# Four engines' step orders rewritten in an adaLN retention and Hadamard-FFN block

## The diff under test

`ORDERS` is written anew for TensorE (PE), VectorE (DVE), ScalarE (ACT) and GpSimd (POOL). The list of SyncE stays as it was and moves to the end of the table. Each list has the same steps as before; no instruction, buffer or wait inside a step is touched. The diff is cut to the first part of each list and to the last rows of PE; units 3 to 7 are reordered in the same way.

```diff
     "PE": steps(
-        "0:cols 0:ht 0:qk 0:vg 0:qkt 0:vg.1 0:rows 0:sc 1:ht 0:cols.1 0:st 0:o 1:qk 0:o.1 1:vg 0:had 0:st.1 "
-        "0:had.1 0:had.2 0:had.3 0:yt 0:had.4 0:had.5 0:proj 1:vg.1 1:qkt 1:st 0:had.6 0:had.7 0:h2t 2:ht 1:sc "
-        "0:up 1:o 1:o.1 2:vg 2:qk 0:up.1 2:vg.1 1:yt 0:down 2:qkt 1:proj 2:st 3:ht 0:up.2 0:up.3 1:h2t 3:qk "
...
-        "7:qkt 7:st 7:vg.1 5:down.1 6:h2t 5:up.3 7:sc 6:up 7:o 7:o.1 5:down.2 5:down.3 6:up.1 7:yt 6:down 7:proj "
+        "0:cols 0:ht 0:qk 0:vg 0:qkt 0:vg.1 0:cols.1 0:sc 1:ht 0:st 0:rows 0:o 0:st.1 1:vg 0:o.1 0:had 0:had.1 "
+        "1:qk 1:vg.1 0:yt 0:had.2 0:had.3 0:proj 2:ht 0:had.4 1:qkt 0:had.5 0:had.6 0:had.7 1:st 0:h2t 2:vg 2:qk "
+        "1:sc 0:up 1:o 1:o.1 2:qkt 2:vg.1 0:up.1 2:st 3:ht 1:yt 0:down 2:st.1 1:proj 0:up.2 3:qk 3:vg 1:h2t "
...
+        "5:up.2 5:down 5:down.1 6:h2t 5:up.3 7:sc 6:up 7:o 7:o.1 5:down.2 5:down.3 6:up.1 7:yt 6:down 7:proj "
         "6:up.2 6:up.3 7:h2t 6:down.1 6:down.2 7:up 7:up.1 6:down.3 7:up.2 7:down 7:up.3 7:down.1 7:down.2 "
         "7:down.3"),
     "DVE": steps(
-        "0:stats 0:norm 0:cols 0:wqk 0:hlo 1:stats 0:rope 1:norm 0:vlo 0:qklo 0:qb 0:vlo.1 0:rows 0:sc 0:sc.1 "
-        "0:cols.1 0:plo 0:st 1:hlo 0:plo.1 0:o 0:w2r 0:w2r.1 0:ss 0:o.1 1:rope 0:ss.1 0:y 0:w13 0:wo 0:y.1 0:st.1 "
-        "2:stats 1:vlo 0:ytlo 3:stats 0:w2 0:proj 1:qklo 2:norm 0:norm2 1:vlo.1 0:w2.1 1:st 0:w13.1 0:h2lo 0:w2.2 "
...
+        "0:stats 0:norm 0:cols 0:wqk 0:hlo 1:stats 0:rope 1:norm 0:vlo 0:qklo 0:qb 0:vlo.1 0:cols.1 0:w2r 0:sc "
+        "0:sc.1 0:st 0:plo 2:stats 1:hlo 0:plo.1 0:w2r.1 0:o 0:rows 0:ss 1:vlo 0:o.1 0:wo 0:ss.1 0:y 0:st.1 "
+        "3:stats 0:y.1 1:rope 1:vlo.1 0:ytlo 0:w2 2:norm 0:w13 0:proj 1:qklo 0:w2.1 0:norm2 2:hlo 0:w2.2 1:st "
...
     "ACT": steps(
-        "0:wqk 0:h 0:wvg 0:vg 0:kspl 0:qkt 0:qb 0:vg.1 0:w13 0:w2r 1:h 0:sc 0:sc.1 0:wo 0:st 0:o 0:w2r.1 0:hadr "
-        "0:ss 0:o.1 0:ss.1 0:w13.1 0:w2 1:vg 0:yt 0:st.1 0:w2.1 0:w2.2 0:w13.2 1:kspl 1:qkt 1:vg.1 0:h2 2:h 1:st "
...
+        "0:wqk 0:h 0:wvg 0:vg 0:qkt 0:qb 0:w2r 0:hadr 0:vg.1 0:w2r.1 0:kspl 0:sc 1:h 0:sc.1 0:w13 0:o 0:st 0:ss "
+        "1:vg 0:wo 0:o.1 0:ss.1 0:st.1 1:vg.1 0:yt 0:w2 1:kspl 0:w13.1 0:w2.1 1:qkt 2:h 0:w2.2 0:h2 0:w13.2 1:st "
...
     "POOL": steps(
-        "0:stats 0:wvg 1:stats 0:rope 0:w2r 0:w2r.1 0:kspl 0:st 0:ss 0:ss.1 0:st.1 2:stats 1:rope 1:kspl 0:proj "
-        "1:st 3:stats 1:ss 1:ss.1 0:hid 2:rope 2:kspl 0:hid.1 1:proj 2:st 0:hid.2 4:stats 3:rope 0:hid.3 2:ss "
...
+        "0:stats 0:wvg 1:stats 0:rope 0:w2r 0:w2r.1 0:kspl 0:st 0:ss 0:ss.1 2:stats 1:rope 1:kspl 3:stats 0:proj "
+        "0:st.1 4:stats 2:rope 1:st 2:kspl 1:ss 1:ss.1 0:hid 1:proj 0:hid.1 2:st 3:rope 0:hid.2 0:hid.3 2:ss "
...
```

More of the change, by code:

```diff
@@ L51 @@
 ORDERS = {
-    "SP": steps(
-        "0:rows 1:qb 2:qb 3:qb 4:qb 5:qb 0:out 1:out 6:qb 7:qb 2:out 3:out 4:out 5:out 6:out 7:out"),
     "PE": steps(
[10 rows of a table removed]
[10 rows of a table added]
         "6:up.2 6:up.3 7:h2t 6:down.1 6:down.2 7:up 7:up.1 6:down.3 7:up.2 7:down 7:up.3 7:down.1 7:down.2 "
@@ L67 @@
     "DVE": steps(
[16 rows of a table removed]
-    "ACT": steps(
[12 rows of a table removed]
-    "POOL": steps(
[7 rows of a table removed]
[16 rows of a table added]
+    "ACT": steps(
[12 rows of a table added]
+    "POOL": steps(
[7 rows of a table added]
+    "SP": steps(
+        "0:rows 1:qb 2:qb 3:qb 4:qb 5:qb 0:out 1:out 6:qb 7:qb 2:out 3:out 4:out 5:out 6:out 7:out"),
 }
```

## The program it belongs to

```python
mod = (_silu(L0_c) @ L0_wmod).reshape(4, 6, 1, -1)
sa, ca, ga, sb, cb, gb = (mod[:, i] for i in range(6))
ga = (2 * (ga >= 0) - 1) * jnp.maximum(jnp.abs(ga), 0.25)     # the same for gb
h = _layernorm(x) * (1 + ca) + sa
q, k = _rope(h @ Wq.T), _rope(h @ Wk.T)          # 4 heads of 32
v = h @ Wv.T                                     # 4 heads of 64
# for each chunk of tokens, with decays gamma of each head:
attn = jnp.einsum('bhid,bhjd->bhij', qi, ki) * dmask[None]
o_intra = jnp.einsum('bhij,bhjv->bhiv', attn, vi)
o_inter = jnp.einsum('bhid,bhdv->bhiv', qi, S) * g_in[None, :, :, None]
S_new = S * g_C[...] + jnp.einsum('bhjd,bhjv->bhdv', ki * g_k[...], vi)
o = o * jax.lax.rsqrt(jnp.mean(o * o, axis=-1, keepdims=True) + EPS) * gnorm_w
x = x + ga * ((o.reshape(b, n, H * dv) * jax.nn.silu(h @ Wg.T)) @ Wo.T)
h = _layernorm(x) * (1 + cb) + sb
x = x + gb * (fwht(jax.nn.silu(h @ W1.T) * (h @ W3.T)) @ W2.T)
```

## The kernel as it stood

| | before |
|---|---|
| median of 3 runs | 268.91 us (268.58 to 270.48) |
| span of the profiled execution | 274.3 us |
| mean granted TensorE clock in it | 0.967 |
| TensorE matmul busy | 262.1 us, 96% |
| VectorE busy | 171.8 us, 63% |
| GpSimd busy | 137.6 us, 50% |
| ScalarE busy | 122.1 us, 45% |

### Profiler output for the unedited kernel

How to read it: one execution, slowest core, us unless ns; L and a number is a source line. 1 busy time by engine, 2 the same in 40 slices (tenths; PEclk the granted TensorE clock), 3 DMA queues, 4 the chain that set the end, 5 groups by cost and what they waited for, 6 DMA issues and landing times.

```text
span 274.3 us, 5156 instructions
## 1 busy us (share of the span) xinstructions
PE 262.1 (96%) x1970; PEld 249.2 (91%) x1970; DVE 171.8 (63%) x347; ACT 122.1 (45%) x249; POOL 137.6 (50%) x159
## 2 busy tenths in 40 slices
PE   8987999979999999999999999999999999999993
PEld 7955998779999989999999999999999999999993
DVE  3369576989977757766658465844656567762322
ACT  2435634465463433634346624533463355324320
POOL 2184153437424981595125881692259527631731
PEclk9997559999999999999999999999999999999999
DMA  5999400100010001000100004001000031000111
GB/s 162 368 389 337 153 0 1 22 20 2 0 36 6 0 4 38 2 0 4 38 0 2 0 2 115 4 0 30 11 4 0 0 90 65 2 0 2 38 39 41
DMA packets 11584, 13.91 MB, mean 51 GB/s; under 512 B 1188, under 2 KB 9892, under 8 KB 11304
## 3 DMA queue, kind: packets, MB, share of 16 engines
q1 hardware_dynamic: 11560, 13.58, 15.4%
HBM read 9.64 MB, written 2.11 MB: 43 GB/s over the span
## 4 chain that ended last, share of the span: by engine, by line
PE 79%; POOL 9%; DVE 6%; DMA 2%; issue 1%; ACT 1%; SPq 1%; DVEq 0%; ACTq 0%
PE pu L329 29%; PE pacc L329 13%; PE pa L329 7%; PE pheads L329 6%; PE pb L329 5%; PE pheads L434 3%; PE pheads L458 3%; PE pstate L356 2%; PE pheads L336 2%; POOL rso L850 2%; PE pheads L460 2%; POOL hid_lo L890 2%; PE pstate L329 2%; DVE qb L617 1%; DMA wmod_sb<-wmod 1%
## 5 line engine op out<-in xcount | busy, mean ns | idle before, releaser
L329 PE MATMUL pu<-h_hi,w_hi 128*128 128x256 f32 x256 | 73.5, 287 | 0.0
L329 PE MATMUL pu<-h_lo,w_hi 128*128 128x256 f32 x256 | 72.4, 283 | 0.0
L329 PE MATMUL pu<-h_hi,w_lo 128*128 128x256 f32 x256 | 72.4, 283 | 0.0
L890 POOL TENSOR_TENSOR hid_lo<-hid,hid_hi 128x512 fp32r<-128x512 f32 x31 | 42.2, 1363 | 37.2 <-ACT hid_hi L837 37.2
L329 PEld LDWEIGHTS pu<-h_hi,w_hi 128*128 128x128 f32 x256 | 49.0, 191 | 0.6
L329 PEld LDWEIGHTS pu<-h_lo,w_hi 128*128 128x128 f32 x256 | 49.0, 192 | 0.1
L329 PEld LDWEIGHTS pu<-h_hi,w_lo 128*128 128x128 f32 x256 | 49.0, 191 | 0.0
L329 PE MATMUL pacc<-w_hi,hid_hi 128*128 128x256 f32 x120 | 35.1, 293 | 0.1
L687 DVE TENSOR_TENSOR hid<-silu,pu 128x512 f32<-128x512 f32 x32 | 21.8, 681 | 21.0 <-PE pu L329 13.8
L329 PE MATMUL pacc<-w_hi,hid_lo 128*128 128x256 f32 x120 | 33.9, 283 | 0.0
L329 PE MATMUL pacc<-w_lo,hid_hi 128*128 128x256 f32 x120 | 33.9, 282 | 0.0
(11 more groups left out here) (137 smaller groups left out, 645.5 us busy)
## 6 DMA issues: line engine op xcount, KB each, us to landing
raw<-w SPq DMA_DIRECT2D x4, 512.0 KB, 9.9
qb<-qkt SPq DMA_DIRECT2D x28, 64.0 KB, 2.0
out<-xres SPq DMA_DIRECT2D x7, 256.0 KB, 2.4
xres<-x SPq DMA_DIRECT2D x1, 1536.0 KB, 13.6
raw_w<-w SPq DMA_DIRECT2D x1, 1024.0 KB, 7.8
wmod_sb<-wmod SPq DMA_DIRECT2D x1, 1024.0 KB, 9.6
gates<-gate_dram SPq DMA_DIRECT2D x1, 1024.0 KB
xres<-x SPq DMA_DIRECT2D x2, 256.0 KB, 4.2
```

What stands on the lines that cost most here:

```text
L329: mm = pe.matmul(ps, a, c, start=start and n == 0, stop=stop and n == len(ops) - 1, skip_group_check=True)
L890: pool.tensor_tensor(hid_lo[:, k % 2], hid32[:, k % 2], hid_hi[:, k % 2].bitcast(F32), ALU.subtract).then_inc(p_hid.sem, 1)
```

## Expected

TensorE was taken to bound the kernel. Gains of 0.6, 1.2 and 0.4 us gave 2.2 us off 268.9, less 0.3 us for new waits: 267.0 us predicted, range 263.8 to 270.2.

## Timing with the edit

Run time went up by 1.1%.

| | before | after |
|---|---|---|
| median of the runs | 269.70 us (268.58 to 273.01, 4 runs) | 272.54 us (271.38 to 272.97, 4 runs) |
| profiled execution: span, its own time | 274.3 us, not at hand | 271.2 us, 272.97 us |
| mean granted TensorE clock | 0.967 | 0.994 |
| TensorE busy in the span | 262.1 us | 257.0 us |
| VectorE busy in the span | 171.8 us | 184.9 us |

The ratio of after to before is 1.0111, with a 95% interval of 1.0073 to 1.0148: the new orders are slower by about 3 us. Ratios leave out the few executions that were clearly slower at a lower clock, so they are not the quotients of the medians beside them.

A forecast was written before the change was run, and what follows sets the result against it.

The forecast's parts named there:

- the 0.3 us for new waits of TensorE: Units 1 to 7: small new waits expected from the new orders, 0.3 us taken off the gain.
- at most 0.8 us: From 60 to 260 us, TensorE busy 199.23 of 200 us: the most that new orders of units 1 to 7 could win.
- The wait for the second unit's query DMAs: Scores of unit 1 wait 1.8 us; two unit 2 projections ahead, nearly 3 us, should cover most: 1.2 us won.
- the 1.8 us forecast for it: Start of the run: 0.6 us from the gap before the first scores plus 1.2 us from unit 1's query wait.
- The gap before the first scores: First 60 us: modulation columns fill the 2.05 us gap, gate rows return in the open; of 7.35 us, 0.6 won.
- The clock: Half clock from 24.3 to 41.4 us: full clock may return a little earlier without a four-column matmul run; 0.4 us won.
- the 8.5 us it cost: From 24.3 to 41.4 us, granted clock 0.50 doubles the cost of work: some 8.5 us lost.
- The rival that I named for the slow side: Narrow matmuls lengthen half clock by 7 us, costing 3.5; unit 1's wait only moves: 272 us; over 1% slower 0.12.

## Review

### Why the prediction was wrong

The prediction said 267.0 us, 2 us faster, with a range of 263.8 to 270.2; measured were 272.54 us beside 269.70, 1.11% slower. The step that failed is the 0.3 us for new waits of TensorE behind the first 60 us: they came to 4.15 us.

- **The main cause.** In the new orders GpSimd starts a subtraction of 0.7 to 1.3 us right after it has made the root of a unit's second norm, in six of the eight units, while VectorE normalizes that unit with this root. The normalizing instruction, a 128x256 float32 `tensor_scalar` with its tensors in SBUF, then takes up to 1.38 us instead of 0.41 (median 0.79), and TensorE, which is the bound, stands for 3.4 us in four units before it can transpose the result. (In one of the four, unit 1, most of the delay is in VectorE's weight subtraction just before it, 1.82 us beside GpSimd and 0.68 without.) It is shown by its removal: with one added wait that keeps GpSimd away until VectorE is done, in these four units alone, the ratio to before fell from 1.0111 to 1.0004, by 2.9 us, and with the wait in all units to 0.9952. The same wait in the old orders, the control, changed nothing beyond the noise (0.9985, interval 0.9956 to 1.0014), and 0.73 us more of VectorE work at that place in each unit of the old orders cost 2.2 us.
- **The same in the Trainium skill.** The Trainium skill's page "SBUF — State Buffer", section "Who interferes with whom", has VectorE and GpSimd share one port pair as an exclusive lock, held for a whole instruction by whoever starts first, and names `tensor_scalar` among the VectorE operations that can take it. The trace agrees: two normalizing instructions lasted 2.59 us beside two GpSimd subtractions of 2.57 us, and 0.74 us without them; the subtractions had started 0.14 us earlier.
- **That the new orders of units 1 to 7 could win at most 0.8 us was right, and its other half failed.** TensorE was busy for 199.23 of 200 us from 60 to 260 us, so nothing could be won there, but all of it could be lost. The prediction put 0.3 us of new waits against this, without a reason for the size; the trace of after has 195.08 us busy, 4.15 us more of standing. That is the term that turned the sign. A stretch without waits was read as a stretch with slack. In the trace of before TensorE began the transposes 0.05 to 1.16 us after the end of the normalization, in units 0, 2 and 5 within 0.11 us; the collisions delayed that end by 1.3 to 1.9 us in the four units where TensorE then stood.
- **Durations were taken as fixed.** The sum moved instructions about with the durations of the old orders. VectorE's busy time went from 171.8 to 184.9 us with the same 347 instructions, 7.0 of these 13.1 us in the normalizing instruction of the second norm (5.9 to 12.9 us), 2.6 us in the split of the scores and 1.5 us in the split of the feed-forward weights.
- **The wait for the second unit's query DMAs, forecast to give 1.2 us,** went away: 1.8 us before, none after. The gain of the start of the run as a whole came out near the 1.8 us forecast for it. The first `up` step began 36.0 us after unit 0's value projection (ahead of which all lists are the same) in the control with the old orders, 37.1 us after it in the new orders, and 37.1 us with GpSimd's wait in four units; but the new orders had by then done two more projections of unit 2, 2.8 us of work. That is 1.7 us ahead, with a mean granted clock of 0.95 in all three. Counted from the start of the span it is only 0.5 and 1.0 us, because the value projection itself began at 14.29 us in the control and at 15.51 and 15.03 us in the other two. Some of the gain went into new waits, as 0.79 us for the low part of a state, which the old orders do not have.
- **The gap before the first scores, forecast to give 0.6 us by putting the modulation columns ahead of it and the gate rows behind,** cannot be read from one profile. It was 2.05 us in the profiled execution of before and 0.8 us in two other kernels with the old orders, but these stood for 1.19 us more just before, for the values of VectorE: 2.0 us in two pieces. What differs is VectorE's pair of unit 1's first norm, again beside GpSimd: 1.68 us in before, where it started ahead of GpSimd's addition, and 2.56 us in the control, where GpSimd's addition started first. In after there is only the 1.19 us piece, and in the kernel with the wait in four units, whose start is the same, only a gap of 1.8 us. Gate rows, gap and columns together took 7.35 us in the profile of before, with the columns at half clock, and 4.6 us in the control, 4.0 in after and 5.8 in the kernel with the wait in four units, so the 0.6 us is neither confirmed nor refuted.
- **The clock, forecast to give 0.4 us.** The profiled execution of before had 17.1 us at half clock (1.2 GHz) from 24.3 us on, behind 1.89 us of gate rows and 2.05 us of standing. The control had two falls of 3.4 us instead (its first `up` step began 7 us earlier than in the profile of before), and after had one. So the long stretch belongs to that execution and not to the order, and the 8.5 us it cost could not be given back; that it was left almost out of the sum was right. The rival that I named for the slow side was a longer half-clock stretch and a wait of unit 1 that only moves, for 272 us. The number comes close by chance. The four runs of after had mean granted clocks of 0.994, 0.987, 0.975 and 0.975 and took 272.97, 271.38, 272.35 and 272.72 us, so the one with the least half clock was the slowest; and unit 1's scores began without a wait.
- **Balance.** 1.7 us won in the start and 4.15 us of standing more behind it give a loss of about 2.4 us; measured were 2.8 us. With GpSimd's wait in all units the new orders took 0.9952 of the time of before, 1.3 us less, which is what a kept gain of the start would look like. With the wait in four units 1.5 us of the new standing are left (197.73 of 200 us busy), about as much as the start wins, and the ratio is 1.0004.

Three things stay open. One is whether the wait in all units really gives more than in four (268.82 and 270.00 us; the intervals of the two ratios overlap), and if so, why. Units 0 and 2 also had stretched normalizations of 1.15 and 1.89 us a pair, and TensorE began their transposes 0.05 us after the end, so they are likely; but the profile of that run lay at a granted clock of 0.65 and can't tell. Another is how much of the gain in unit 1 belongs to the weight subtraction and how much to the normalization, as the added wait frees both. The third is what the other stretched VectorE instructions cost (the split of the scores went from 840 to 998 ns on average); they were not tested one by one.

### What to carry to other kernels

Where the bounding engine shows no waits, look up how long after its last input each step starts. Here that slack was 0.05 to 1.2 us, and a collision took 1.3 to 1.9 us; such a stretch has next to nothing to win and much to lose. When steps of GpSimd or VectorE move, check which SBUF-to-SBUF instructions of the two will now run at the same time, above all the ones between a projection and the next transposes; one wait that keeps the less urgent engine away for 0.9 us was worth 2.9 us here. Take two profiles of before when the clock row shows a dip, and add up neighbouring gaps before sizing one of them: 2.05 us in one piece was 1.19 and 0.8 us in the next profile.

### What the runs showed of the hardware

Of two colliding instructions the one that started second became longer. When GpSimd's two subtractions started first, by 0.14 us, they took 2.57 us beside the normalizing pair and 2.54 us without it, and the pair 2.59 and 0.74 us. When VectorE's weight subtraction started first, by 0.17 us, it kept its 0.69 us, and GpSimd's subtraction took 1.65 us instead of 1.30. The blocked time shows as a longer instruction and not as idle time, so VectorE's list of waits shows nothing of it. The stretch at half clock near the start differs between executions of the same TensorE order: 17.1 us in the profile of before, and in the control two dips of 3.4 us, one of them in the same window (mean clock 0.90 there). The times of before spread from 268.02 to 275.45 us in 23 runs, more than the difference in question here; the three above 273 us had mean granted clocks of 0.962 to 0.969, the others 0.974 to 0.987.
